# Projections and attention of a fused block in one program, with the second half of the queries made late and the first weight chunks loaded in the state-space stage

## The edit

- The blocks of projection and attention become one block, `attend`. Its tiles for the normalised rows, the turned rows, the rotary products and sums lie in the memory of the probabilities, and its PSUM banks are shared.
- SyncE issues the loads of the first eight weight chunks at the end of its list in the state-space stage. In that stage W lies in the memory of the magnitudes, A in that of the phases, and KT in that of B; VectorE waits for V before it writes W.
- SyncE loads each of the first two parts right after its store. The third part is stored and loaded after the row maxima of group 0 have been sent.
- TensorE makes the values before the third part's projection, and waits itself for the loads of the first two parts.
- VectorE makes the rotary products of the third part after the maxima of group 0; GpSimd makes its sums and its low part, ScalarE its high part.
- ScalarE copies the values before chunks 3 to 6, and takes chunks 7 and 8 after the high part of the third.

```diff
+        A = tables[:, 4 * BLOCKS:4 * BLOCKS + 2 * NW, :].rearrange("p (s k) h -> p s k h", s=2)
...
-        V, W = sb("ssm_v", [P, 2, STEP, TAB]), sb("ssm_w", [P, 2, BLOCKS, TAB])
-        A, B = sb("ssm_a", [P, 2, NW, TAB]), sb("ssm_b", [P, 2, NW, TAB])
-        KT = sb("ssm_kt", [GROUPS * STEP, 64, BLOCKS])
+        V, W = sb("ssm_v", [P, 2, STEP, TAB]), magv[:, :, :].rearrange("p (s k) h -> p s k h", s=2)
+        B = sb("ssm_b", [P, 2, NW, TAB])
+        KT = B[0:GROUPS * STEP].rearrange("p s k h -> p (s k h)")[:, 0:64 * BLOCKS].rearrange("p (r c) -> p r c", c=BLOCKS)
...
+            for i in range(signs.RING):
+                signs.load(sp, i)
...
             ch.wait(products)
+            dve.wait_ge(s_v, 4)
...
-def project(nc, env, heads, X, signs):
...
-def attention(nc, env, heads, X, signs):
+def attend(nc, env, heads, X, signs):
...
+        first_pair, next_pair = (prob[:, m].rearrange("p h t -> p (h t)") for m in range(2))
+        Z = first_pair[:, 0:NT * D].rearrange("p (t d) -> p t d", t=NT)
+        zT = next_pair[:, 0:KC * SEQ].rearrange("p (k t) -> p k t", k=KC)
+        products = next_pair[:, KC * SEQ:2 * KC * SEQ].rearrange("p (j t) -> p j t", j=4)
+        rot = next_pair[:, 2 * KC * SEQ:3 * KC * SEQ].rearrange("p (u e t) -> p u e t", u=2, e=2)
...
-        psS = [ctx.enter_context(nc.psum_tensor(f"psS{i}", [P, 512], F32)) for i in range(RING)]
-        psW = [ctx.enter_context(nc.psum_tensor(f"psW{i}", [P, 512], F32)) for i in range(2)]
+        psE = [ctx.enter_context(nc.psum_tensor(f"psE{i}", [P, 2, 512], F32)) for i in range(2)]
+        psL = ctx.enter_context(nc.psum_tensor("psL", [P, 512], F32))
+        psV = psL[:, 0:NT * KV * DK].rearrange("p (t g d) -> p t g d", t=NT, g=KV)
+        psS, psW = [psE[0][:, 0, :], psE[0][:, 1, :], psE[1][:, 0, :]], [psE[1][:, 1, :], psL[:, :]]
...
+        PARTS_OF = ((KV * PAIRS, "wk", 0), (P, "wq", 0), (P, "wq", P))
+        LATE = len(PARTS_OF) - 1
...
-            heads.load(sp, 2)
+            def stores(u):
+                for part in range(2):
+                    sp.wait_ge(s_hi, 2 * u + 2)
+                    if part:
+                        sp.wait_ge(s_lo, 2 * u + 2) if u < LATE else sp.wait_ge(s_lo_late, 2)
+                    heads.store_part(sp, u, part)
+            sp.wait_ge(heads.s_fill, 48)
+            for u in range(LATE):
+                stores(u)
+                heads.load(sp, u)
...
+                if g == 0:
+                    stores(LATE)
+                    heads.load(sp, LATE)
...
+                if head == 0:
+                    pe.wait_ge(s_prod, 8)
...
+            pe.wait_ge(env["s_attn_w"], 64)
...
+            def values():
+                for t, (t0, r, p0) in enumerate(((0, P, 0), (P, P, 0), (2 * P, 64, 0), (2 * P, 64, 64))):
+                    for k in range(KC):
+                        mm = nc.tensor.matmul(psV[p0:p0 + r, min(t, 2)].rearrange("p g d -> p (g d)"), zT[:, k, t0:t0 + r], env["wv"][:, k, :],
+                                              start=(k == 0), stop=(k == KC - 1))
+                mm.then_inc(s_v, 1)
...
+            for u, (rows, name, c0) in enumerate(PARTS_OF):
+                if u == LATE:
+                    values()
+                    pe.wait_ge(s_prod, 4)
...
+            for u in range(LATE):
+                pe.wait_ge(heads.s_in[u], 32)
...
+            def early(chunks):
+                for i in chunks:
+                    signs.sign(act, i)
+                    signs.size(act, i)
+            def high_parts(u):
+                rows = PARTS_OF[u][0]
+                for eo in range(2):
+                    act.wait_ge(s_rot_late, eo + 1) if u == LATE else act.wait_ge(s_rot, 2 * u + eo + 1)
+                    nc.scalar.copy(parts[0:rows, u, 0, eo], rot[0:rows, u % 2, eo]).then_inc(s_hi, 1)
+            of_part = [sum(signs.DURING_PROJECTION[:u]) for u in range(LATE + 2)]
+            for u in range(LATE):
+                early(range(of_part[u], of_part[u + 1]))
+                high_parts(u)
+            nc.scalar.activation(warm_exp[:, :], ident[:, 0:1], ACT.Exp)
...
             for i in range(signs.RING, first + EARLY):
                 signs.load(act, i)
-            for i in range(first, first + EARLY):
-                signs.sign(act, i)
-                signs.size(act, i)
+            early(range(of_part[LATE], first + EARLY // 2))
+            high_parts(LATE)
+            early(range(first + EARLY // 2, first + EARLY))
...
+            def turn_products(u, rows):
+                dve.wait_ge(s_qk, u + 1)
+                dve.wait_ge(env["s_rope"], 16)
+                if u == 0:
+                    for j in range(4):
+                        half = slice((j % 2) * rows, (j % 2 + 1) * rows)
+                        nc.vector.tensor_tensor(products[0:rows, j, :], psE[0][half, 0, 0:SEQ], rope[half, j, :], ALU.mult).then_inc(s_prod, 1)
+                else:
+                    for j in range(2):
+                        nc.vector.tensor_tensor(products[:, 2 * j:2 * j + 2, :], psE[u % 2][:, :, 0:SEQ], rope[:, 2 * j:2 * j + 2, :],
+                                                ALU.mult).then_inc(s_prod, 1)
+            for u, (rows, _, _) in enumerate(PARTS_OF[:LATE]):
+                turn_products(u, rows)
+                dve.wait_ge(s_prod, 2 * u + 4)
+                nc.vector.tensor_tensor(rot[0:rows, u % 2, 0, :], products[0:rows, 0, :], products[0:rows, 1, :], ALU.subtract).then_inc(s_rot, 1)
+                nc.vector.tensor_tensor(rot[0:rows, u % 2, 1, :], products[0:rows, 2, :], products[0:rows, 3, :], ALU.add).then_inc(s_rot, 1)
+                for eo in range(2):
+                    dve.wait_ge(s_rot, 2 * u + eo + 1)
+                    dve.wait_ge(s_hi, 2 * u + eo + 1)
+                    nc.vector.tensor_tensor(parts[0:rows, u, 1, eo], rot[0:rows, u % 2, eo], parts[0:rows, u, 0, eo], ALU.subtract).then_inc(s_lo, 1)
...
+                    if m == 0 and unit == UNITS - 1:
+                        turn_products(LATE, P)
...
+            def late_parts():
+                tt, u = nc.gpsimd.tensor_tensor, LATE
+                pool.wait_ge(s_prod, 8)
+                pool.wait_ge(s_lo, 2 * LATE)
+                tt(rot[:, u % 2, 0, :], products[:, 0, :], products[:, 1, :], ALU.subtract).then_inc(s_rot_late, 1)
+                tt(rot[:, u % 2, 1, :], products[:, 2, :], products[:, 3, :], ALU.add).then_inc(s_rot_late, 1)
+                for eo in range(2):
+                    pool.wait_ge(s_rot_late, eo + 1)
+                    pool.wait_ge(s_hi, 2 * u + eo + 1)
+                    tt(parts[:, u, 1, eo], rot[:, u % 2, eo], parts[:, u, 0, eo], ALU.subtract).then_inc(s_lo_late, 1)
             for g in range(-AHEAD, KV):
                 if g >= 0:
                     for h in range(GQ - 1):
                         causal(GQ * g + h)
                 if g + AHEAD < KV:
                     max_parts(g + AHEAD)
+                if g == -AHEAD:
+                    late_parts()
...
-        state_space(nc, env, ssm, X, heads)
         signs = Signs(nc, sb, sem, w1, w2)
+        state_space(nc, env, ssm, X, heads, signs)
+        signs.more(sb)
...
-            project(nc, env, heads, X, signs)
-            attention(nc, env, heads, X, signs)
+            attend(nc, env, heads, X, signs)
```

More of the change, by code:

```diff
@@ L141, with state_space @@
 MAGNITUDE = 0x7FFFFFFF
-def state_space(nc, env, ssm_in, X, heads):
+def state_space(nc, env, ssm_in, X, heads, signs):
     with ExitStack() as ctx:
@@ L556, in load @@
         engine.dma_start(high, rows[0:DK]).then_inc(self.s_in[u], 16)
-def project(nc, env, heads, X, signs):
[L561 to L676, removed]
-            for _ in range(CLOCK):
-                nc.tensor.matmul(psV[:, 0].rearrange("p g d -> p (g d)"), ident, consts[:, 0:KV * DK], start=True, stop=True)
[L680 to L690, removed]
-                if u == 0:
-                    for k in range(KC):
-                        for eo in range(2):
-                            mm = nc.tensor.matmul(psE[0][eo * rows:(eo + 1) * rows, 0, 0:SEQ], env[name][:, k, eo, :], zT[:, k, :],
-                                                  start=(k == 0), stop=(k == KC - 1))
-                else:
-                    for eo in range(2):
-                        for k in range(KC):
-                            mm = nc.tensor.matmul(psE[u % 2][:, eo, 0:SEQ], env[name][:, k, eo, c0:c0 + P], zT[:, k, :],
-                                                  start=(k == 0), stop=(k == KC - 1))
-                mm.then_inc(s_qk, 1)
-            for t, (t0, r, p0) in enumerate(((0, P, 0), (P, P, 0), (2 * P, 64, 0), (2 * P, 64, 64))):
-                for k in range(KC):
-                    mm = nc.tensor.matmul(psV[p0:p0 + r, min(t, 2)].rearrange("p g d -> p (g d)"), zT[:, k, t0:t0 + r], env["wv"][:, k, :],
-                                          start=(k == 0), stop=(k == KC - 1))
-            mm.then_inc(s_v, 1)
@@ L728, in attention @@
```

(99 more changed lines are left out.)

6 lines of the change are left out of this document (added).

## What the kernel has to compute

```python
def reference(...):
    h = ssm_kernel(log_dt, B, inv_A_real, A_imag, C=x)        # 8 x 192 x 512: K = 2 Re(sum_n C exp(dtA l))
    h = jnp.concatenate([h, txt], axis=1)                      # 8 x 320 x 512
    h = h + attention(_layernorm(h), Wq, Wk, Wv, Wo)
    h = h + feed_forward(_layernorm(h), w1, b1, w2, b2)
    return h

def attention(x, Wq, Wk, Wv, Wo):                              # 32 heads of 16, 8 of keys and values
    q, k, v = heads of x @ Wq, x @ Wk, x @ Wv
    q, k = _rope(q), _rope(k)
    scores = einsum('bhgqd,bhkd->bhgqk', q, k) / sqrt(16) + causal_mask
    return merge(softmax(scores) @ v) @ Wo

def bit_linear(x, w, b):                                       # both layers of feed_forward, gelu between them
    x_q = activation_quant(simple_rms_norm(x))                 # rounded to steps of max|x| / 127 per row
    return x_q @ (jnp.sign(w) * jnp.mean(jnp.abs(w))).T + b    # w1 2048 x 512, w2 512 x 2048
```

## Where the time went without the edit

| | |
|---|---|
| time, median of 3 runs | 182.66 us (181.33 to 182.66) |
| time of the profiled execution | 181.75 us |
| span of the profiled core (7, the slowest) | 180.3 us |
| spans of the eight cores | 173.5 to 180.3 us |
| busy: PE, DVE, ACT, POOL | 127.7, 120.9, 118.0, 45.5 us |
| state-space stage, up to | 52.9 us |
| projection block | 52.9 to 79.4 us |
| attention, then feed-forward | from 79.4 us |
| granted clock of TensorE, 74 to 78 us, 79 to 85 us, 86 to 88 us | 0.81, 0.50, 0.81 |
| DMA share, 76 to 78 us | 1.00 |

### Profiler output for the unedited kernel

One profiled execution on the slowest core, in us unless ns is written; L12 is line 12 of the kernel. 1 busy time (PEld: TensorE's weight loads), 2 busy tenths in 40 slices (PEclk: granted clock), 3 DMA queues, 4 the chain that ended last, 5 costly groups with the idle time before them and its releaser, 6 DMA issues. The chain is left out here.

```text
span 180.3 us, 3291 instructions; the slowest of 8 cores (173.5 to 180.3 us)
## 1 busy us (share of the span) xinstructions
PE 127.7 (71%) x1180; PEld 76.1 (42%) x1180; DVE 120.9 (67%) x272; ACT 118.0 (65%) x261; POOL 45.5 (25%) x141
## 2 busy tenths in 40 slices
PE   0000000099856999539899998989998999999991
PEld 0000000099854567524455553434343354445570
DVE  2999999991175475418995597682528859988411
ACT  4999995394042869529664798666972847995430
POOL 1000000000005000001155154252300657997700
PEclk9999999999999988865888888888888888888888
DMA  5999992000009994739133333149600000000102
GB/s 101 258 327 316 229 218 64 0 4 4 4 10 249 290 333 161 158 79 217 12 119 121 116 123 117 21 140 324 160 4 0 0 0 0 0 2 0 62 0 87
DMA packets 7743, 19.97 MB, mean 111 GB/s; under 512 B 880, under 2 KB 3888, under 8 KB 7248
## 3 DMA queue, kind: packets, MB, share of 16 engines
q1 hardware_dynamic: 6576, 15.58, 32.5%
q10 hardware_dynamic: 1152, 4.19, 7.5%
HBM read 18.25 MB, written 1.47 MB: 109 GB/s over the span
## 5 line engine op out<-in xcount | busy, mean ns | idle before, releaser
L490 PE MATMUL psK<-ssm_phases,ssm_v 128*32 128x32 f32 x384 | 11.8, 283 | 36.5 <-ACT ssm_phases L277 36.5
L991 DVE TENSOR_REDUCE mx<-psP 128x2 f32<-128x512 f32 (+2 forms) x40 | 23.1, 604 | 13.4 <-PE psP L818 8.2
L490 PEld LDWEIGHTS psK<-ssm_phases,ssm_v 128*32 128x32 f32 x384 | 11.7, 195 | 36.5 <-issue 36.5
L958 ACT ACTIVATE prob<-psS 128x512 f32<-128x512 f32 x32 | 18.7, 604 | 9.3 <-PE psS L845 9.0
L1109 ACT ACTIVATE w_signs<-w_stage 128x1024 bf16<-128x1024 f32 x16 | 16.9, 1054 | 7.5 <-PEq L561 4.3
L1068 POOL TENSOR_SCALAR_AFFINE_SELECT prob<-prob 128x256 f32<-128x256 f32 x32 | 12.9, 407 | 19.8 <-ACT prob L958 19.1
L1115 ACT ACTIVATE w_stage<-w_stage 128x1024 f32<-128x1024 f32 x16 | 16.9, 1059 | 0.3
L716 PE MATMUL psP<-sb_wo,att 128*128 128x512 f32 (+1 forms) x32 | 14.1, 712 | 0.0
L635 POOL MEMSET ln_power<- 128x3 f32 x1 | 0.1, 100 | 51.7 <-POOLq L146 51.7
L277 ACT ACTIVATE ssm_phases<-ssm_w,consts 128x960 f32<-128x960 f32 (+2 forms) x8 | 7.3, 1000 | 5.2 <-DVE ssm_w L467 5.2
L869 PE MATMUL psW<-prob,heads_v 128*32 128x192 f32 (+1 forms) x128 | 10.1, 441 | 0.8 <-POOL prob L1068 0.8
(11 more groups left out here) (211 smaller groups left out, 321.9 us busy)
## 6 DMA issues: line engine op xcount, KB each, us to landing
w_stage<-in_w SPq DMA_DIRECT2D x8, 512.0 KB, 9.6
w_stage<-in_w ACTq DMA_DIRECT2D x8, 512.0 KB, 3.8
heads_q<-in_padding SPq DMA_DIRECT2D x1, 1920.0 KB, 21.8
sb_wq<-in_wq SPq DMA_DIRECT2D x1, 1024.0 KB, 9.1
sb_wo<-in_wo SPq DMA_DIRECT2D x1, 1024.0 KB, 15.0
b_rows<-in_b SPq DMA_DIRECT2D x1, 1024.0 KB, 6.6
rope<-in_rope SPq DMA_DIRECT2D x1, 640.0 KB, 6.6
q_rows<-rope_parts SPq DMA_DIRECT2D x4, 160.0 KB, 3.6
```

What stands on the lines that cost most here:

```text
L490: mm = nc.tensor.matmul(psK[b][j * STEP:(j + 1) * STEP, row - r0], V[:, part, :, h], apart[:, part, :, :, h], start=(part == 0), stop=(par ...
L958: nc.scalar.activation(prob[:, (g // 2) % 2, i % (2 * GQ), :], o[:, :], ACT.Exp, scale=DK ** -0.5).then_inc(s_exp, 1)
L991: done(nc.vector.tensor_reduce(to, of, AX.X, ALU.max, negate=True), n)
```

## On the chip

Change in run time: +4.6%.

The changed kernel takes 189.92 us (median of 4 runs, 189.54 to 191.48), the kernel before 182.0 us (180.8 to 182.66): a ratio of 1.046, 95% interval 1.042 to 1.051. It is 8 us slower, outside the forecast range of 178.6 to 184.2 us.

What follows compares the result with a forecast made beforehand. A DMA chain storing and reloading the first half of the queries was taken to set the first maxima's start; TensorE is busy thereafter. Sum: -2.9 + 1.5 + 1.0 - 0.7 = -1.1 us, giving 181.5 us, between 178.6 and 184.2.

Steps and rivals of the forecast that it cites:

- The first maxima start 2.9 us earlier: Between state-space stage and attention: first half of queries stored at 68.7, loaded at about 72, landing near 76.5 us; -2.9 us.
- The premise: Before the change, 4 MB of weight chunks stand in the DMA queue ahead of the key and query transfers.
- The products between the maxima give back 1.5 us: Rotary products of the queries' second half, 1.55 us on VectorE, fall between two groups of maxima; +1.5 us.
- A new wait of 1 to 2 us ahead of group 4: Second half's reload lands near 16 to 17 us after the first maxima; likely wait, counted +1.0 us, partly overlapping.
- 0.7 us come back because the clock does not fall in the shorter gap: TensorE's clock not falling in the shorter gap before the first maxima, with the block's end removed: -0.7 us.
- The strongest counter-case: Late half's reload lands only 18 to 19 us after the first maxima, TensorE stalls over 4 us; kernel takes 184.5 us.

## Afterwards

### Why the prediction was wrong

The main cause of the outcome is the postponed third part (heads 16 to 31 of the queries). Its sums, store and reload were put behind the row maxima of group 0, and group 4 needs them. With that part put back in time (which also moves chunk 8's load back), the kernel ran at 1.0006 times the time of the kernel before (0.9953 to 1.0058) instead of 1.046, and the median span of the cores at a mean granted clock above 0.92 fell from 181.8 to 172.05 us. With only chunk 8's load moved that span was 180.15 us: 1.65 us come back by moving that load, which then meets the third part's transfers, and the other 8.1 us stay as long as the third part is late.

The forecast added up three terms. On core 7 they were, forecast and measured: the first maxima -2.9 and +1.7 us (1.9 of it a later start of the block); from there to group 4, products and wait, +2.5 and +5.2 us; clock and the rest -0.7 and +1.0 us. So the largest miss in the sum is the gain at the first maxima, which did not come, and next the wait ahead of group 4. Point by point, with medians of the eight cores where no core is named:

- **"The first maxima start 2.9 us earlier": failed.** They started 1.4 us later (80.6 against 79.2 us, median of the cores). The mechanism was there: with chunk 8's load moved away, they came 24.0 us after the block's start instead of 26.0. Even that is a gain of 2.0 us and not 2.9. Two things ate it. ScalarE's load of chunk 8, 512 KB, is issued at about 71 us in the changed kernel, within 1 us behind the store of the first half: from store to reload it took 5.1 us instead of the 3.2 us that it takes both before and with the load moved. And the block itself starts 1.3 us later. The premise was wrong too: the 4 MB of chunks had nearly all passed before these transfers. In the kernel before only one packet of their size passed on core 7 after 70 us, while the first half was loaded back from 72.41 us; the DMA engines were at 1.00 from 76 to 78 us with the parts' own stores and reloads. What the chunks did hold up is the keys' store, 6.0 us to its reload with them in the joined block and 3.2 us without (core 7). The reload did land sooner, 5.0 us instead of 7.0 on core 7.
- **Not in the sum at all: the state-space stage.** The forecast took the early loads as free. They put a gap of 0.9 to 1.7 us into TensorE's 384 small products on five of eight cores in the profiled execution. All six kernels with the loads there show such gaps, and the two without them show none. In the kernel before with the early loads alone, the block started 1.4 us later and the first maxima came 1.2 us sooner after it; the median span was 173.1 us against 173.15 us, and the ratio of 1.007 (1.003 to 1.011) rests on two executions. So the price is paid and nearly won back. The gap is, by all signs, the engine waiting for its instructions. They come in packets of 16 KB through a DMA queue of their own; the first of them in this stretch passed at 39.4 us on core 7 before and at 42.7 us after, behind the chunks' traffic (DMA engines at 0.87 from 36 to 44 us, 0.02 before). The profile does not name the engine that this queue serves, but in all 37 gaps of the six kernels TensorE went on 1.2 to 1.5 us after the end of that packet, and on the cores where it ended by 42.4 us there was no gap. The Trainium skill, Runtime: NRT & Kernel Launch, section Instruction fetch mechanics, says that an engine's instructions are streamed in blocks through a DMA queue of their own, and that crossing a block is mostly hidden; the trace agrees on the blocks and the queue, but by that the gap should be hardly seen, while the trace has 0.89 us on core 7.
- **"The products between the maxima give back 1.5 us": right within what the runs resolve.** Made once more in a kernel with the third part in time, they cost 1.9 us up to group 4 and 0.95 to 1.3 us of the span.
- **"A new wait of 1 to 2 us ahead of group 4", counted as 1.0: right in kind, too small.** The store was forecast 9 us after the first maxima and was issued after 8.5. The landing of the reload was forecast at 16 to 17 us, and TensorE resumed at 18.5. Part of this is a slip in the forecast's own sum: 9, 3.6 and 4 to 6 us give 16.6 to 18.6 us, and the forecast went on with the lower end. The two spans were 3.2 us from store to reload and 6.8 us from the reload's issue to group 4. Against the 12.7 us of the kernel with the third part in time, group 4 came 5.8 us late. With 1.9 us for the products, 3.9 us are left for the wait, not 1.0. Some 1.8 us of it go with chunk 9's load, 512 KB that ScalarE issues next to the reload. On the six cores where it is issued 0.05 to 0.6 us behind the reload, group 4 starts 6.7 to 7.4 us after the reload's issue; on the two where it comes 1.2 to 1.3 us behind, 5.0 and 5.3 us. With the eight chunks loaded in the joined block the cores divide in the same way: 6.4 to 7.2 us where it comes 0.5 to 0.65 us behind, 5.0 to 5.2 us where it comes 0.7 to 1.3 us behind.
- **"0.7 us come back because the clock does not fall in the shorter gap": failed.** The gap ahead of the first maxima stayed at 4.15 us (4.59 before, core 7). The granted clock again was 0.50 from 80 to 86 us, and after the new wait 0.52 from 100 to 103 us. The stretch from group 4 to the end grew by 1.0 us on that core, and from group 4 to group 5 it already took 6.55 us instead of 5.31. How much of this is the clock and how much the work that the wait held up was not told apart.
- **The strongest counter-case** was that the reload lands 18 to 19 us after the first maxima, with a stall of over 4 us and 184.5 us in all. The reload did what this case says, on core 7 to 18.9 us and 4.20 us; the time was 5.4 us above. It still contained the gain at the first maxima, and that term alone was off by 4.3 us.

Why moving the computing did not help: with the products and sums made ahead of the maxima, the third part was ready at 82.6 us on core 7, yet its store waited in SyncE's list until 90.14 us, and group 4 still started 18.1 us after the first maxima. Store, reload and landing in a row, 10 us, come behind that. The Trainium skill, DMA: Bandwidth & Descriptors, section Anatomy of one DMA, puts a fixed cost of about 2 us on a transfer issued by GpSimd, most of it between the last byte and the semaphore. This reload is issued by SyncE, and the trace has less: its last packets pass until 99.6 us on core 7 and TensorE goes on at 100.01 us, and on the eight cores 0.4 to 1.2 us lie between the two.

What stays open: chunk 9's share is read from a comparison of cores, as that load was not moved by itself; and no run has the third part's store ahead of the row maxima in SyncE's list, so what that place alone costs is not known.

### What to carry to other kernels

A round trip through DRAM belongs as early as its data allow; before postponing one to free an engine for 1.5 us, count its whole chain (here 10 us from the store's issue to the first use) against the time until its reader needs it, and look at which list the issuing engine keeps it in. A bulk load from another engine's queue counts as part of that chain when it starts within it: 512 KB beside a store or beside a reload added about 2 us. A stretch in which DMA idles is not free for bulk loads either: TensorE's own instructions come through the same DMA engines, and its row of short products ran out of them before the next 16 KB had passed.

### What the runs showed of the hardware that was not expected

- TensorE's row of 384 products of 32 columns, unbroken at 11.5 to 11.9 us with DMA idle, broke after 220 of them for 0.9 to 1.7 us on five of eight cores when weight chunks passed at 317 GB/s just before (0.2 to 2.0 us on the 37 cores with a gap in the six kernels with these loads). It went on 1.2 to 1.5 us after the end of a 16 KB instruction packet, which passed about 3 us later than without the chunks.
- A store of 2 x 160 KB reached its reload in 3.2 us, also on most cores of the kernel before, where 4 MB of loads issued 15 us ahead of it were just ending (3.1 to 4.3 us), but in 5.0 to 6.1 us with 512 KB issued from ScalarE within 1 us behind it.
- A reload of 480 KB took 5.0 to 5.3 us from its issue to the first use with a 512 KB load issued 1.2 us or more behind it, and 6.7 to 7.4 us with that load within 0.6 us. The last packets were few and slow: 17 in its queue in the last 1.6 us on core 7, 2% of the DMA engines' time.
